# Spreading a count window's rounds between projection tiles, and reordering two steps of a graph-network loop

### Which function is being tuned?

```python
xn = layernorm(x)
# graph part
neigh = segment_sum(xn[src], dst) / max(degree, 1)
h = leaky_relu(xn @ W_self + neigh @ W_neigh + b)
gnn = h / max(norm(h, axis=1), 1e-12)
# mix part: linear attention over the nodes, 8 heads
q, k, v = split(xn @ w_qkv)
mix = attention(elu(q) + 1, elu(k) + 1, v) @ w_proj + b_proj
x = x + gnn + mix
# feed-forward with ternary weights, groups of 128
x = x + (silu(ln(x) @ Wg.T) * (ln(x) @ Wu.T)) @ Wd.T
```

### Which lines change?

Three edits. First, the first window starts after projection tile 3: its head is counted there, and one tail round each is counted after tiles 3, 4, 5 and 6, with VectorE making its rows after the addition of the tile before; the remaining tail rounds follow after tile 7, window 1 moves from tile 7 to tile 8. Second, in the loop ScalarE evicts the turned weight tile (`turned`) ahead of the row norm of the previous destination tile instead of behind it. Third, VectorE makes the tail rows of window 12 and the head rows of window 14 before its last two low parts of the neighbour product instead of behind them.

```diff
--- before.py
+++ after.py
@@ -259,7 +259,8 @@
             n = w % WPT
             return cnt[q][w // WPT % CNT_PAIRS][:, :, n * WD:(n + 1) * WD]
 
-        MIX_WINDOWS = {4: 0, 7: 1, 9: 2}
+        SPLIT_FIRST, SPLIT_ROUNDS = 3, 4
+        MIX_WINDOWS = {SPLIT_FIRST + SPLIT_ROUNDS: 0, 8: 1, 9: 2}
         HEAD_LEAD = 2
         P_WINDOWS = 3
         LOOP_WINDOWS = P_WINDOWS + NT - 1
@@ -777,12 +778,12 @@
                     ternary(LOOP_UNITS + 2 * s)
                 for w in beside[-2:-1]:
                     counts_out(w)
+                if s <= SCALED_FIRST:
+                    turned(LOOP_UNITS + 2 * s - 1)
                 if s >= 1:
                     norm_of(s - 1)
                 if s < SCALED_FIRST:
                     rounded(LOOP_UNITS + 2 * s + 2)
-                if s <= SCALED_FIRST:
-                    turned(LOOP_UNITS + 2 * s - 1)
                 if s < SCALED_FIRST:
                     ternary(LOOP_UNITS + 2 * s + 1)
                 for w in beside[-1:]:
@@ -1104,13 +1105,24 @@
                 for u in range(PAIRS):
                     pair_rows(w, w % HEADS * RCH + PAIR * u, chunk_at(first, PAIR * u)).then_inc(head_ready, 1)
 
+            def split_tails():
+                return dve.snap(tail_rounds(words[0], 8)), dve.snap(first_chunk(0) + RCH)
+
+            def split_rows(k):
+                tails, first = split
+                with dve.If(tails > k):
+                    for u in range(PAIRS):
+                        dve.wait_ge(tail_free, k * PAIRS + (u + 1))
+                        pair_rows(0, TAIL + PAIR * u, chunk_at(first, k * RCH + PAIR * u)).then_inc(tail_ready, 1)
+
             def tail_rows_of(w):
                 t = w // WPT
-                tails = dve.snap(tail_rounds(words[w // 2], FIELD * (w % 2) + 8))
+                done = SPLIT_ROUNDS if w == 0 else 0
+                tails = split[0] if w == 0 else dve.snap(tail_rounds(words[w // 2], FIELD * (w % 2) + 8))
                 last = dve.snap(turn[0] + tails)
-                with dve.If(tails > 0):
+                with dve.If(tails > done):
                     first = dve.snap(first_chunk(w) + RCH - turn[0] * RCH)
-                    with dve.Fori(turn[0], last) as r:
+                    with dve.Fori(turn[0] + done, last) as r:
                         for u in range(PAIRS):
                             dve.wait_ge(tail_free, r * PAIRS + (u + 1))
                             pair_rows(w, TAIL + PAIR * u, chunk_at(r * RCH + first, PAIR * u)).then_inc(tail_ready, 1)
@@ -1144,15 +1156,17 @@
                     if i == 1:
                         for w in range(HEAD_LEAD):
                             head_rows_of(w)
+                        split = split_tails()
+                    if SPLIT_FIRST <= i + 1 < SPLIT_FIRST + SPLIT_ROUNDS:
+                        split_rows(i + 1 - SPLIT_FIRST)
                     if i + 1 in MIX_WINDOWS:
                         w = MIX_WINDOWS[i + 1]
                         head_rows_of(w + HEAD_LEAD)
                         tail_rows_of(w)
 
             for i in range(NT):
-                if i < NT - 1:
-                    tail_rows_of(P_WINDOWS + i)
-                    head_rows_of(P_WINDOWS + i + HEAD_LEAD)
+                tail_rows_of(P_WINDOWS + i)
+                head_rows_of(P_WINDOWS + i + HEAD_LEAD)
                 if i >= 1:
                     neighbours_low(i - 1)
             neighbours_low(NT - 1)
@@ -1219,8 +1233,9 @@
             for s in range(NT):
                 beside = loop_windows(s)
                 for w in beside[:-2]:
-                    tail_rows_of(w)
-                    head_rows_of(w + HEAD_LEAD)
+                    if w > LOOP_WINDOWS:
+                        tail_rows_of(w)
+                        head_rows_of(w + HEAD_LEAD)
                 if s >= 3:
                     normed_low_T(s - 3)
                 if s >= 2:
@@ -1408,15 +1423,14 @@
             rounds = []
             turn = [0]
 
-            def count_window(w):
+            def pair_counts(w, m):
+                for n in range(PAIR):
+                    last = pe.matmul(ps[:, A_BANK + w % 2, 0:KEYS], lo_hot[0:UK, m + n, :], key_hot[0:UK, m + n, :],
+                                     start=False, stop=False, skip_group_check=True)
+                return last
+
+            def count_head(w):
                 bank = A_BANK + w % 2
-
-                def pair_counts(m):
-                    for n in range(PAIR):
-                        last = pe.matmul(ps[:, bank, 0:KEYS], lo_hot[0:UK, m + n, :], key_hot[0:UK, m + n, :],
-                                         start=False, stop=False, skip_group_check=True)
-                    return last
-
                 if w == 0:
                     pe.wait_ge(gnn_const, 2)
                     pe.wait_ge(y_ready, NT)
@@ -1426,15 +1440,30 @@
                 pe.matmul(ps[:, bank, 0:2], zero16[:, :], zero16[:, 0:2], start=True, stop=False, skip_group_check=True)
                 for u in range(PAIRS):
                     pe.wait_ge(head_ready, PAIRS * w + u + 1)
-                    last = pair_counts(w % HEADS * RCH + PAIR * u)
+                    last = pair_counts(w, w % HEADS * RCH + PAIR * u)
                 last.then_inc(head_free, 1)
-                tails = pe.snap(tail_rounds(rounds[w // WPT], 6 * (w % WPT)))
+
+            def tails_of(w):
+                return pe.snap(tail_rounds(rounds[w // WPT], 6 * (w % WPT)))
+
+            def split_counts(k):
+                with pe.If(split > k):
+                    for u in range(PAIRS):
+                        pe.wait_ge(tail_ready, k * PAIRS + (u + 1))
+                        pair_counts(0, TAIL + PAIR * u).then_inc(tail_free, 1)
+
+            def count_window(w):
+                bank = A_BANK + w % 2
+                if w:
+                    count_head(w)
+                done = 0 if w else SPLIT_ROUNDS
+                tails = tails_of(w) if w else split
                 end = pe.snap(turn[0] + tails)
-                with pe.If(tails > 0):
-                    with pe.Fori(turn[0], end) as r:
+                with pe.If(tails > done):
+                    with pe.Fori(turn[0] + done, end) as r:
                         for u in range(PAIRS):
                             pe.wait_ge(tail_ready, r * PAIRS + (u + 1))
-                            pair_counts(TAIL + PAIR * u).then_inc(tail_free, 1)
+                            pair_counts(w, TAIL + PAIR * u).then_inc(tail_free, 1)
                 turn[0] = end
                 pe.matmul(ps[:, bank, 0:2], zero16[:, :], zero16[:, 0:2], start=False, stop=True,
                           skip_group_check=True).then_inc(a_done, 1)
@@ -1488,6 +1517,11 @@
                     node_rows(i, PROJ_, K_BANK + i % 2, yT).then_inc(mix_done, 1)
                     for n in mix_slots(i):
                         weight_T(n - 1)
+                    if i == SPLIT_FIRST:
+                        split = tails_of(0)
+                        count_head(0)
+                    if SPLIT_FIRST <= i < SPLIT_FIRST + SPLIT_ROUNDS:
+                        split_counts(i - SPLIT_FIRST)
                     if i in MIX_WINDOWS:
                         count_window(MIX_WINDOWS[i])
             pe.wait_ge(w_ready, SELF_ - 1)
```

### What did one profiled run look like?

One profiled execution on the slowest core, in us unless ns is written; L12 is line 12 of the kernel. 1 busy time (PEld: TensorE's weight loads), 2 busy tenths in 40 slices (PEclk: granted clock), 3 DMA queues, 4 the chain that ended last, 5 costly groups with the idle time before them and its releaser, 6 DMA issues.

```text
span 501.0 us, 9600 instructions
## 1 busy us (share of the span) xinstructions
PE 465.9 (93%) x2748; PEld 392.9 (78%) x2748; DVE 399.5 (80%) x967; ACT 326.6 (65%) x783; POOL 178.8 (36%) x173
## 2 busy tenths in 40 slices
PE   3999999998979889989999999999999999999994
PEld 2778788788845567758788888886999999999984
DVE  5848745466885679866788888679999999999986
ACT  5276465613254678864887788448787877788771
POOL 2309400800400000000000000003799999999994
PEclk9989999999997999998999999999999999999997
DMA  8956232200122333322222221121111110100005
GB/s 307 370 211 208 81 112 64 84 1 2 26 80 51 92 92 93 88 82 66 65 65 66 80 81 34 31 77 33 32 33 31 33 34 31 32 12 3 1 1 204
DMA packets 34025, 38.74 MB, mean 77 GB/s; under 512 B 2350, under 2 KB 23246, under 8 KB 33968
## 3 DMA queue, kind: packets, MB, share of 16 engines
q1 hardware_dynamic: 33696, 37.69, 24.0%
q10 hardware_dynamic: 272, 0.36, 0.2%
HBM read 31.16 MB, written 6.89 MB: 76 GB/s over the span
## 4 chain that ended last, share of the span: by engine, by line
PE 67%; DVE 16%; issue 6%; ACT 6%; DVEq 3%; DMA 2%; SPq 0%; ACTq 0%
PE ps L1317 23%; PE ps L1590 20%; PE ps L1606 10%; PE ps L1416 5%; PE ps L1518 4%; DVE key_hot L1087 3%; PE ps L1307 1%; DVE lo_hot L1083 1%; PE ps L1333 1%; DMA raw_w<-in_L_mix_w_qkv 1%; PE ps L1455 1%; DVE stats L898 1%; PE ps L1404 1%; ACT raw_f L691 1%; DVE x_sb L1202 1%
## 5 line engine op out<-in xcount | busy, mean ns | idle before, releaser
L567 POOL TENSOR_TENSOR up_s<-gate_s,up_s 128x512 f32<-128x512 f32 (+2 forms) x33 | 36.1, 1093 | 211.2 <-DVE up_s L1245 211.2
L1590 PE MATMUL ps<-xnT_h,t_w 128*128 128x384 f32 (+2 forms) x264 | 94.1, 357 | 1.2 <-DVE gate_s L1245 0.9
L1590 PE MATMUL ps<-xnT_l,t_w 128*128 128x384 f32 (+2 forms) x264 | 92.8, 352 | 0.0
L576 POOL TENSOR_TENSOR accT<-down_s,accT 128x512 f32<-128x512 f32 (+2 forms) x62 | 68.0, 1098 | 10.1 <-ACT down_s L818 9.0
L1083 DVE TENSOR_TENSOR lo_hot<-iota,edge 125x256 f16<-125x256 f16 x122 | 51.3, 421 | 22.9 <-issue 13.3
L1317 PE MATMUL ps<-w_h,xnT_h 128*128 128x512 f32 (+1 forms) x160 | 67.3, 421 | 1.4 <-DVE xnT_l L925 1.4
L1317 PE MATMUL ps<-w_l,xnT_h 128*128 128x512 f32 (+1 forms) x160 | 64.7, 404 | 0.0
L1245 DVE SCALAR_TENSOR_TENSOR gate_s<-ps,sc,gate_s 128x512 f32<-128x512 f32 (+2 forms) x99 | 63.7, 643 | 1.1 <-ACT gate_s L818 0.5
L1317 PE MATMUL ps<-w_h,xnT_l 128*128 128x512 f32 (+1 forms) x160 | 64.4, 402 | 0.0
L1245 DVE SCALAR_TENSOR_TENSOR up_s<-ps,sc,up_s 128x512 f32<-128x512 f32 (+2 forms) x99 | 63.5, 642 | 0.0
L1087 DVE TENSOR_SCALAR key_hot<-iota,edge 125x320 f16<-125x320 f16 x244 | 62.1, 296 | 0.1
(11 more groups left out here) (165 smaller groups left out, 1030.6 us busy)
## 6 DMA issues: line engine op xcount, KB each, us to landing
piece<-in_L_ffn_w_gate SPq DMA_DIRECT2D x11, 256.0 KB, 3.7
piece<-in_L_ffn_w_up SPq DMA_DIRECT2D x11, 256.0 KB, 3.2
piece<-in_L_ffn_w_down SPq DMA_DIRECT2D x11, 256.0 KB, 4.0
raw_f<-in_L_ffn_w_gate SPq DMA_DIRECT2D x11, 256.0 KB, 2.9
raw_f<-in_L_ffn_w_up SPq DMA_DIRECT2D x11, 256.0 KB, 2.9
ternary_gate_up<-t_out SPq DMA_DIRECT2D x22, 128.0 KB, 2.9
raw_f<-in_L_ffn_w_down SPq DMA_DIRECT2D x11, 256.0 KB, 3.1
tb_w<-ternary_gate_up SPq DMA_DIRECT2D x11, 256.0 KB, 2.8
```

Source lines behind the costliest of these rows:

```text
L567: pool.tensor_tensor(up_s[:, full_of(t) % 3, 0:w], gate_s[:, full_of(t) % 2, 0:w], up_s[:, full_of(t) % 3, 0:w], ALU.mult).then_inc(hid_re ...
L576: pool.tensor_tensor(acc_rows(t, slot), down_s[:, (add_turn(t, slot) - 1) % 3, 0:c1 - c0], acc_rows(t, slot), ALU.add).then_inc(added, 1)
L1590: last = pe.matmul(group_rows(t, slot), t_w[:, j % 3, part, n, :], xnT[q][:, n, c0:c1], start=(q == 0), stop=(q == 1))
```

### How long did it take before?

| what | value |
|---|---|
| time, median of 3 runs | 499.73 us (499.68 to 499.92) |
| the profiled execution's own time, its span | 502.86 us, 501.0 us |
| busy share: TensorE, VectorE, ScalarE, GpSimd | 93%, 80%, 65%, 36% |
| `lo_hot` rows of a pair of chunks (L1083) | 421 ns, 122 times |
| `key_hot` rows of one chunk (L1087) | 296 ns, 244 times |
| count matmul (L1416) | 305 ns, 244 times |

### Faster or slower?

The edit saved 2.4% of the run time.

The changed kernel takes 487.90 us (487.79 to 488.25) against 499.83 us before, a ratio of 0.976 (95% interval 0.9737 to 0.9783): 11.9 us faster. Its profiled execution has a span of 486.4 us.

The account below looks back on a forecast made before the run. Two places were taken as bound by VectorE's one-hot count rows, not TensorE: mix stage and loop's start. Gains 6.4 + 3 + 0.5 - 0.5 = 9.4 us gave about 490.3 us, range 487 to 495 us.

Parts of the forecast that it names:

- the one named first: Mix stage: VectorE's one-hot count rows hold TensorE about 10.5 us at the first window; spreading its rounds hides four under projections.
- VectorE's one-hot rows, not TensorE, hold the mix stage: First count window: TensorE held 144.23 to 154.71 us for about 4 us of work, each round's rows costing VectorE about 1.8 us.
- two rounds remain behind projection tile 7: Mix stage: two rounds and later windows' rows, without lead, hold TensorE some 2 to 3 us behind each of tiles 7, 8, 9.
- the mix stage gains 6.4 us: Mix stage: its end comes at about 173 us instead of 179.42 us, 6.4 us gained by spreading the first window.
- the loop's start gains 3 us: Loop's start: rows made in VectorE's earlier idle time, about 3.7 us of them; 3 us should reach the end.
- the slow clock: Loop's start: the five microseconds after TensorE's wait for rows run at 0.66 of the clock; no gain summed for it.
- this gain reaches the end: Loop's start to 298 us: the chain lies on VectorE without a gap, so nearly all of about 3.7 us, 3 us, arrives.
- the eviction is worth 0.5 us: Late in the loop: weight eviction ahead of the norm saves a wait at the eviction of 301.50 us, 0.5 us.
- costs 0.5 us of late norms: Loop: 0.5 us allowed back for norms that end 0.6 us later.
- the rival of nine late norms: Loop: nine norms 0.6 us late on VectorE's chain, mix gain eaten, loop's start gaining nothing: about 505 us; chance of slower 0.04.

### Why was the prediction right, and which of its steps were off?

Forecast were about 490.3 us, between 487 and 495 us, and faster; measured were 487.90 us against 499.83 us. The main cause is the one named first: VectorE's one-hot rows held TensorE at the first count window, and spreading that window's rounds over projection tiles hid most of them. With the spreading alone the mix stage was 7.26 us shorter and the kernel took 493.13 us instead of 499.87 us; with the windows at the same places but the rounds kept together, the stage was only 0.97 us shorter.

- That VectorE's one-hot rows, not TensorE, hold the mix stage: right. Before, the 28 count matmuls of the first window, a head and six tail rounds, held TensorE from 144.23 to 154.71 us, 10.48 us; TensorE alone needs 1.11 us for eight of them at full clock, so about 3.9 us for all. Spread, five of the six tail rounds wait for nothing, and the window holds TensorE for 5.41 us in five places.
- That two rounds remain behind projection tile 7 and hold TensorE for 2 to 3 us: right, 2.64 us. Behind projection tiles 8 and 9 the next two windows hold it for about 3.3 us each, a little more than forecast and as long as in the kernel before.
- That the mix stage gains 6.4 us: 0.85 us too small. Of the 7.25 us measured, 5.07 us are the shorter holds for the first window, 1.07 us is the product behind it (2.79 us instead of 3.86 us), and 1.0 us is a wait of TensorE for a weight tile of ScalarE that is gone. This last term the forecast did not price. Before, ScalarE stood 7.6 us in one wait for the first window's counts, with weight tiles behind it in its program. With the windows moved and the rounds kept together, TensorE's wait was gone too. That it is the missing 0.85 us is argued from its size, as the forecast gives its 6.4 us only as a whole.
- That the loop's start gains 3 us: the mechanism was right, the size too small. With VectorE's rows of windows 12 and 14 made sooner, and nothing else, the neighbour stage with the loop's first self product was 4.42 us shorter. The first self product took 2.89 us instead of 4.39 us, which is 1.50 us; the shorter hold at the counts ahead of it is the other 2.92 us. The forecast had named the slow clock and left it out of the sum.
- That this gain reaches the end because the chain from there to 298 us lies on VectorE without a gap: the outcome was right, the path was misread. In the kernel before, the chain lies on TensorE from 224.06 to 241.16 us, passes ScalarE's copy of the counts and the first norm, and enters VectorE at 243.91 us (lines below). So the gain stood on TensorE's own chain when the loop began. The loop took 104.47 us with the sooner rows alone, 104.43 us before.
- That the eviction is worth 0.5 us where the chain leaves VectorE, and costs 0.5 us of late norms: the place was right and the first term too small, 1.25 us; the second is 0.53 us. Alone, the eviction ahead of the norm shortened the loop by 0.72 us. VectorE's wait for the first norm grew from 0.7 to 1.2 us; the rival of nine late norms did not come about.

The chain of the kernel before where the loop starts (start us, us, what):

```profile
240.60 0.56 PE ps L1416 x4
...
241.24 0.44 ACT cnt_h L684
...
243.91 0.16 DVE col L1200
```

The gains that missed were all forecast too small: in the stages of the two traces the gain is 12.34 us, where the sum had 9.4 us.

On the slow products behind the two stalls (3.86 us behind the first window and 4.39 us at the loop's start, where 2.8 to 2.9 us is usual): the Trainium skill, in "TensorE: Matmul & The Clock Gate", section "What's actually happening", says that the engine's clock is halved when it has been idle and restored by activity. The trace agrees in part. With the first window's rounds kept together behind projection tile 7 the granted clock was 0.50, that is 1.2 GHz, after a stretch in which TensorE was busy for 2.88 us of five, and it was 1.00 where TensorE was kept fed; but none of TensorE's waits for rows there was longer than 1.0 us, so the fall came without one long idle time.

On the spreading: the Trainium skill, in "Perfetto Trace Analysis", section "Optimization Strategy", says that interleaving stretches bound by different engines may help. The trace agrees: with rounds of rows bound by VectorE put one by one between projections bound by TensorE, the mix stage took 41.22 us, and with the rounds kept together 47.51 us.

### What carries over to other kernels?

When one engine waits round after round for another's small products, count the rounds (here, the matmuls of the window) and put each behind a tile of the waiting engine's own work, with its producer one tile ahead; moving the whole block elsewhere only moved the stall here (0.97 us gained instead of 7.26 us). A producer's work that stands behind a wait in its own program, and does not need what it waits for, belongs ahead of that wait. When such a stall is removed, count beside the idle time the slow product behind it, as a gain that may or may not come: here 1.50 us on 2.92 us.

### What did the runs show of the hardware that was not expected?

The fall of the clock did not follow from the length of the stall. With the first window moved and its rounds kept together, the loop's start had the code of the kernel before and the same stall, 2.12 us and then 0.3 us of waiting for VectorE's rows, but the clock stayed at 1.00. TensorE's first count behind the stall, the kernel before first:

```profile
223.31 0.44 PE L1416 MATMUL ps<-key_hot,lo_hot 125*128 125x320 f16 x2 [2.12 <-DVE key_hot L1087]
```

```profile
221.41 0.45 PE L1426 MATMUL ps<-key_hot,lo_hot 125*128 125x320 f16 x2 [2.12 <-DVE key_hot L1088]
```

Busy time by stretch, the kernel before first (after the stretch its length, then the busy time of TensorE, its weight loads, VectorE, ScalarE and GpSimd, the granted clock, DMA share, GB/s):

```profile
220.00:223.00 3.00, 1.18 (x8) 0.48 (x6) 1.30 (x4) 1.37 (x4) 0.00 (x0) 1.00 0.46 131
223.00:226.00 3.00, 2.38 (x13) 1.63 (x14) 2.62 (x11) 1.13 (x3) 0.00 (x0) 0.83 0.00 0
226.00:229.00 3.00, 3.00 (x9) 2.30 (x9) 2.96 (x12) 0.85 (x2) 0.00 (x0) 0.60 0.28 70
```

```profile
220.00:223.00 3.00, 1.27 (x9) 0.67 (x10) 2.66 (x11) 0.31 (x1) 0.00 (x0) 1.00 0.05 16
223.00:226.00 3.00, 3.00 (x16) 2.27 (x13) 2.62 (x11) 1.66 (x4) 0.00 (x0) 1.00 0.02 8
```

The first self product took 2.89 us there and 4.39 us before, and that stage was 1.54 us shorter than before though nothing in it was changed. So the clock's 1.50 us is a price that such a stall may or may not bring; what decides it in these two executions was not tried.
